# Attention with transposed scores: the maximum from a single-pass product, carried as a 97th row, queries spread by DMA

### What is the reference?

```python
h = layernorm(x) * (1 + ca) + sa
# attention: 32 heads, latent of 32 for keys and values, 64 rotary dimensions shared by all heads
q = rmsnorm(h @ wq_a.T, qln) @ wq_b.T              # per head: 64 nope + 64 rotary
ckv, k_pe = split(h @ wkv_a.T, [32])
kv = rmsnorm(ckv, kvln) @ wkv_b.T                  # per head: 64 nope keys + 128 values
scores = einsum('bqhd,bkhd->bhqk', q_full, k_full) * softmax_scale
attn = softmax(where(causal, scores, min), -1)
x = x + ga * (einsum('bhqk,bkhd->bqhd', attn, v) @ wo.T)
h = layernorm(x) * (1 + cb) + sb
x = x + gb * bitlinear(bitlinear(h, w_gate) * bitlinear(h, w_up), w_down)
```

### Which lines change?

The scores are computed transposed, with keys on partitions and the queries of one, two or four heads side by side as moving columns, in eleven units for a group of four heads. They come out as the attention-times-values product needs them, so nothing is transposed behind the exponential. The maximum has to be known before: a product of the high parts alone, in the old layout, is masked and reduced by VectorE, transposed (128 x 16), negated by ScalarE and sent by DMA into a 97th row of the queries, against which the keys have a row of ones. The causal mask is added by a bf16 product with the identity. The sums over keys are products of the probabilities with ones; their inverse is exp(-ln) on ScalarE and one Newton step on VectorE. Queries are produced with dimensions on partitions (32 dimensions of four heads), rotated and split there, and six DMAs of 256 KB a group spread them to 96 rows per head; each starts when the scores of two groups before have been computed. The work is ordered by a list for each group, and x is loaded again for the residual.

```diff
+S_UNITS = [(0, 0, 1), (0, 1, 1), (0, 2, 1), (0, 3, 1), (1, 0, 1), (1, 1, 1), (1, 2, 1), (1, 3, 1),
+           (2, 0, 2), (2, 2, 2), (3, 0, 4)]
+PE_GROUP = [("D", 0), ("D", 1), ("X", 0), ("S", 0), ("D", 2), ("S", 1), ("D", 3), ("S", 2), ("S", 3), ("S", 4),
+            ("X", 1), ("D", 4), ("S", 5), ("D", 5), ("G", 0), ("X", 2), ("S", 6), ("S", 7), ("D", 6), ("S", 8),
+            ("D", 7), ("S", 9), ("S", 10), ("D", 8), ("U", 0), ("D", 9), ("U", 1), ("U", 2), ("U", 3), ("M", 0),
+            ("V", 0), ("V", 1), ("V", 2), ("V", 3)]
...
@@ SyncE @@
+            def spread(dst, row, slot, done):
+                sp.dma_start(dst[row * HALF:(row + 1) * HALF, :, :].bitcast(F32),
+                             st[:, slot, :]).then_inc(done, 16)
...
+                for g in range(G):
...
+                    if g + 2 < G:
+                        sp.wait_ge(s_done, (u + 1) * N_S)
                         alone(sp)
+                        load_q(b, g + 2)
...
@@ ScalarE @@
+            def max_row(b, g, bank):
...
+                act.activation(mrow_sb[:], ps[0:HG * TC, bank, 0:P], ACT.Copy, scale=-1.0).then_inc(mrow_done, 1)
+                act.wait_ge(mrow_done, u + 1)
+                alone(act)
+                act.dma_start(qh[g % 2][QD:QD + 1, :, :].bitcast(F32), mrow_sb[:].bitcast(F32)).then_inc(m_in, 16)
...
+                act.activation(p_of(kc, h0, nh), ps_of(kc, nh, (g * N_S + i) % 3), ACT.Exp,
+                               scale=SCALE).then_inc(e_done, 1)
...
+                act.activation(r0[:], ps[:, SUM_BANK, :], ACT.Ln).then_inc(ln_done, 1)
+                act.wait_ge(ln_done, u + 1)
+                act.activation(r0[:], r0[:], ACT.Exp, scale=-1.0).then_inc(r0_done, 1)
...
@@ TensorE @@
+            def queries(g, a, bank):
...
+                pe.matmul(ps[:, bank, :], wq_sb[:, w * P:(w + 1) * P], qnT[:], start=True, stop=True).then_inc(qx_ps, 1)
...
+            def maxes(b, g, k, bank):
...
+                    m = pe.matmul(ps[:, bank, off:off + n], qh[g % 2][0:QD, h, qc * P:(qc + 1) * P], k_hi[0:QD, 0:n],
+                                  start=True, stop=True)
...
+            def scores(b, g, i):
...
+                if i == 0:
+                    pe.wait_ge(m_in, (u + 1) * 16)
+                    pe.wait_ge(qhi_in[g % 2], landed(b, g))
+                    pe.wait_ge(qlo_in[g % 2], landed(b, g))
...
+                pe.matmul(o, k_hi[0:QD + 1, k], hi[0:QD + 1, h0:h0 + nh, kc * P:], start=True, stop=False)
+                pe.matmul(ps_of(kc, nh, bank)[:, :, 0:P], mask[:, S - P:S],
+                          ident_b[:].unsqueeze(1).broadcast_to((P, nh, P)), start=False, stop=False)
+                pe.matmul(o, k_lo[0:QD, k], hi[0:QD, h0:h0 + nh, kc * P:], start=False, stop=False)
+                pe.matmul(o, k_hi[0:QD, k], lo[0:QD, h0:h0 + nh, kc * P:], start=False, stop=True).then_inc(s_done, 1)
...
+            def sums(b, g, kc):
...
+                    m = pe.matmul(ps[h * KVR:(h + 1) * KVR, SUM_BANK, kc * P:], ones[:], p_of(kc, h, 1)[:, 0, :],
+                                  start=(kc == 0), stop=(kc == TC - 1))
...
@@ VectorE @@
+            def maxes(b, g, k, bank):
...
+                    dve.tensor_tensor_reduce(ps[:, bank, off:off + n], ps[:, bank, off:off + n], mask[:, S - n:S],
+                                             1.0, NEG, ALU.add, ALU.max,
+                                             mt[:, h * TC + qc:h * TC + qc + 1]).then_inc(d_red, 1)
```

More of the change, by code:

```diff
@@ L207, in adaln_block @@
     kl_done = sem("kl_done")
[L208 to L214, removed]
-    s_done = sem("s_done")
[L216 to L223, removed]
+    qx_ps = sem("qx_ps")
+    rope = sem("rope")
+    rsum = sem("rsum")
+    hx_done = sem("hx_done")
+    ha_done = sem("ha_done")
+    lo_done = sem("lo_done")
+    lo_abs = sem("lo_abs")
+    qhi_in = [sem(f"qhi_in{i}") for i in range(2)]
+    qlo_in = [sem(f"qlo_in{i}") for i in range(2)]
+    d_done = sem("d_done")
+    d_red = sem("d_red")
+    mt_ps = sem("mt_ps")
+    mrow_done = sem("mrow_done")
+    m_in = sem("m_in")
+    s_done = sem("s_done")
+    e_done = sem("e_done")
+    sum_done = sem("sum_done")
+    ln_done = sem("ln_done")
+    r0_done = sem("r0_done")
+    norm = sem("norm")
     av_done = sem("av_done")
-    r_done = sem("r_done")
-    rsb_done = sem("rsb_done")
     ut_done = sem("ut_done")
@@ L465, in queries @@
                 act.wait_ge(su_wqps, i + 1)
[L466 to L467 removed]
+                for g in range(4):
+                    m = act.activation(wq_sb[:, (4 * i + g) * QW:(4 * i + g) * QW + P].rearrange("p (c h) -> p h c", h=HG),
+                                       ps[:, 3 - i, g * P:(g + 1) * P].rearrange("p (h c) -> p h c", h=HG), ACT.Copy)
+                m.then_inc(su_wqsb, 1)
             sums(0, gate_raw, 16)
@@ L688, in _, with q_sums, q_lows @@
         def _(pool):
[L689 to L697, removed]
-            def batch(b, with_next, first):
[L700 to L710, removed]
+            def q_sums(b, g, which):
+                u = b * G + g
+                if which == 0:
+                    pool.wait_ge(rope, u * 4 + 3)
+                    pool.tensor_tensor(st[:, 0, :], st[:, 0, :], st[:, 2, :], ALU.subtract).then_inc(rsum, 1)
+                else:
+                    pool.wait_ge(rope, u * 4 + 4)
+                    pool.tensor_tensor(st[:, 3, :], st[:, 3, :], st[:, 1, :], ALU.add).then_inc(rsum, 1)
+            def q_lows(b, g, which):
+                u = b * G + g
+                x_, hi = ((0, 2), (3, 1))[which]
+                pool.wait_ge(hx_done, u * 2 + which + 1)
+                pool.tensor_tensor(st[:, x_, :].bitcast(F32R), st[:, x_, :], st[:, hi, :],
+                                   ALU.subtract).then_inc(lo_done, 1)
+            def batch(b, with_next, first):
+                for g in range(G):
+                    if g + 2 < G:
+                        for which in range(2):
+                            q_sums(b, g + 2, which)
+                        for which in range(2):
+                            q_lows(b, g + 2, which)
                 for t in range(3):
@@ L713, in batch @@
                 if with_next:
-                    for p in range(7):
-                        rotate((b + 1) * H, p, p // 4, p % 4, p < 4)
+                    for g in range(2):
+                        for which in range(2):
+                            q_sums(b + 1, g, which)
+                        for which in range(2):
+                            q_lows(b + 1, g, which)
                 for t in range(TC):
@@ L719, in batch @@
                                        ALU.add).then_inc(y_done, 1)
-            for p in range(7):
-                rotate(0, p, p // 4, p % 4, p < 4)
+            for g in range(2):
+                for which in range(2):
+                    q_sums(0, g, which)
+                for which in range(2):
+                    q_lows(0, g, which)
             batches(pool, batch)
@@ new lines, in _, with high_abs, high_rot @@
+            act.preload_act_table_set("natural_log_exp_and_others")
+            def high_abs(b, g, bank):
+                u = b * G + g
+                act.wait_ge(qx_ps, u * 3 + 3)
+                if not (type(b) is int and b == 0 and g == 0):
+                    act.wait_ge(qhi_in[(g - 1) % 2], landed(b, g - 1))
+                act.activation(st[:, 4, :].bitcast(F32R), ps[:, bank, :], ACT.Copy).then_inc(ha_done, 1)
+            def high_rot(b, g, which):
+                u = b * G + g
+                act.wait_ge(rsum, u * 2 + which + 1)
+                x_, hi = ((0, 2), (3, 1))[which]
+                act.activation(st[:, hi, :].bitcast(F32R), st[:, x_, :], ACT.Copy).then_inc(hx_done, 1)
@@ new lines, in max_row @@
+            def max_row(b, g, bank):
+                u = b * G + g
+                act.wait_ge(mt_ps, u + 1)
+                if not (type(b) is int and b == 0 and g == 0):
+                    act.wait_ge(m_in, u * 16)
+                act.activation(mrow_sb[:], ps[0:HG * TC, bank, 0:P], ACT.Copy, scale=-1.0).then_inc(mrow_done, 1)
+                act.wait_ge(mrow_done, u + 1)
+                alone(act)
+                act.dma_start(qh[g % 2][QD:QD + 1, :, :].bitcast(F32), mrow_sb[:].bitcast(F32)).then_inc(m_in, 16)
@@ new lines, in exps, with inverse @@
+            def exps(b, g, i):
+                u = b * G + g
+                kc, h0, nh = S_UNITS[i]
+                act.wait_ge(s_done, u * N_S + i + 1)
+                act.activation(p_of(kc, h0, nh), ps_of(kc, nh, (g * N_S + i) % 3), ACT.Exp,
+                               scale=SCALE).then_inc(e_done, 1)
+            def inverse(b, g):
+                u = b * G + g
+                act.wait_ge(sum_done, u + 1)
+                if not (type(b) is int and b == 0 and g == 0):
+                    act.wait_ge(ut_done, u)
+                act.activation(r0[:], ps[:, SUM_BANK, :], ACT.Ln).then_inc(ln_done, 1)
+                act.wait_ge(ln_done, u + 1)
```

(209 more changed lines are left out.)

491 lines of the change are left out of this document (182 added, 309 removed), and 4 rows, old and new, of the table OUT_FILL.

### What did one profiled run look like?

How to read it: one execution, slowest core, us unless ns; L and a number is a source line. 1 busy time by engine, 2 the same in 40 slices (tenths; PEclk the granted TensorE clock), 3 DMA queues, 4 the chain that set the end, 5 groups by cost and what they waited for, 6 DMA issues and landing times.

```text
span 1165.5 us, 22669 instructions
## 1 busy us (share of the span) xinstructions
PE 1098.3 (94%) x6662; PEld 832.5 (71%) x6662; DVE 782.6 (67%) x2548; ACT 638.3 (55%) x1672; POOL 185.9 (16%) x422
## 2 busy tenths in 40 slices
PE   7769999998999999999898999999899999999897
PEld 1647777765877787774786887875687787875585
DVE  3768888756557888856445888875535888874522
ACT  0538887753224878762322787872423778783321
POOL 0021212101013222201003222200101322210101
PEclk9769999999999999999999999999899999999999
DMA  8911211201001000001001000000100100000000
GB/s 346 303 57 39 78 38 38 77 1 46 1 1 46 2 0 0 1 1 43 4 1 45 5 1 0 0 2 1 46 1 1 47 1 0 0 1 1 1 1 37
DMA packets 15751, 38.19 MB, mean 33 GB/s; under 512 B 2389, under 2 KB 4949, under 8 KB 14581
## 3 DMA queue, kind: packets, MB, share of 16 engines
q1 hardware_dynamic: 15672, 37.24, 9.2%
HBM read 32.99 MB, written 4.24 MB: 32 GB/s over the span
## 4 chain that ended last, share of the span: by engine, by line
PE 84%; DVE 5%; issue 2%; ACT 2%; POOL 0%; POOLq 0%; DVEq 0%; ACTq 0%
PE ps L1005 13%; PE ps L923 12%; PE ps L910 10%; PE ps L855 8%; PE ps L828 7%; PE ps L856 7%; PE ps L857 7%; PE ps L975 6%; PE ps L1026 6%; PE ps L839 4%; PE ps L294 2%; PE ps L938 1%; PE ps L948 1%; DVE ut_sb L1157 1%; PE ps L985 1%
## 5 line engine op out<-in xcount | busy, mean ns | idle before, releaser
L745 ACT ACTIVATE pr<-pr,stat 128x512 f32<-128x512 f32 (+3 forms) x512 | 281.5, 551 | 69.0 <-DVE stat L1103 69.0
L1097 DVE CUSTOM_DVE_ANT_0 pr<-ps,mask 128x512 f32<-128x512 f32 (+3 forms) x512 | 239.0, 489 | 53.5 <-PE ps L857 31.8
L855 PE MATMUL ps<-k_hi,q_hi 96*128 96x512 f32 (+3 forms) x512 | 187.4, 366 | 7.0 <-issue 3.6
L923 PE MATMUL ps<-ident,pr 128*128 128x128 f32 x1280 | 163.6, 275 | 2.8 <-ACT pr L745 2.8
L856 PE MATMUL ps<-k_lo,q_hi 96*128 96x512 f32 (+3 forms) x512 | 165.3, 323 | 0.0
L857 PE MATMUL ps<-k_hi,q_lo 96*128 96x512 f32 (+3 forms) x512 | 165.2, 323 | 0.0
L923 PEld LDWEIGHTS ps<-ident,pr 128*128 128x128 f32 x1280 | 143.5, 141 | 19.6 <-issue 16.1
L855 PEld LDWEIGHTS ps<-k_hi,q_hi 96*128 96x128 f32 x512 | 96.5, 189 | 67.5 <-issue 47.0
L760 ACT ACTIVATE pts<-ps 128x768 f32<-128x768 f32 (+1 forms) x128 | 108.6, 849 | 30.7 <-PE ps L923 30.7
L696 POOL TENSOR_TENSOR qs<-rot 128x128 f32<-128x128 f32 x128 | 58.4, 457 | 397.3 <-DVE rot L1074 397.0
L910 PE MATMUL ps<-g_sb,ut_sb 128*128 128x512 f32 x256 | 116.2, 594 | 0.0
(11 more groups left out here) (139 smaller groups left out, 1776.2 us busy)
## 6 DMA issues: line engine op xcount, KB each, us to landing
wo_g<-wo SPq DMA_DIRECT2D x8, 1024.0 KB, 4.6
x_sb<-x SPq DMA_DIRECT2D x4, 1024.0 KB, 5.7
out<-ut_sb SPq DMA_DIRECT2D x16, 256.0 KB, 2.0
gate_raw<-wg SPq DMA_DIRECT2D x1, 2752.0 KB, 23.7
up_raw<-wu SPq DMA_DIRECT2D x1, 2752.0 KB, 14.4
down_raw<-wd SPq DMA_DIRECT2D x1, 2560.0 KB, 18.4
stage<-wmod SPq DMA_DIRECT2D x2, 1024.0 KB, 6.5
stage<-wmod SPq DMA_DIRECT2D x1, 2048.0 KB, 12.2
```

Of the source, the lines that this page charges most:

```text
L745: m = act.activation(pp, pp, ACT.Exp, bias=stat[:, 8 + 4 * (x_ % 2) + qc:9 + 4 * (x_ % 2) + qc], scale=SCALE, accum_out=stat[:, 16 + 4 * ( ...
L855: pe.matmul(o, q_hi[0:QD, w % 2, q], k_hi[0:QD, 0:n], start=True, stop=False)
L923: m = pe.transpose(ps[:, 2 + off // 512, off % 512:off % 512 + P], pr[:, j % 2, P_OFF[qc] + kc * P:P_OFF[qc] + (kc + 1) * P], ident[:])
L1097: dve.tensor_tensor_reduce(pr[:, w % 2, P_OFF[qc]:P_OFF[qc] + n], ps[:, bank, off:off + n], mask[:, S - n:S], 1.0, NEG, ALU.add, ALU.max, ...
```

### How fast was the old version?

| | |
|---|---|
| median of three runs | 1165.0 us |
| span of the profiled execution | 1165.5 us |
| TensorE busy | 1098.3 us (94%) |
| VectorE busy | 782.6 us (67%) |
| ScalarE busy | 638.3 us (55%) |
| GpSimd busy | 185.9 us (16%) |
| HBM read, written | 32.99 MB, 4.24 MB |

### What was expected?

TensorE, busy throughout, was taken to set attention's pace: 61 us saved over 32 groups, less 19 us of stall and 10 us of longer start, leaves 32 us gained: 1133 us, range 1085 to 1185.

### What happened to the run time?

Change in run time: +30.1%.

The changed kernel takes 1516.12 us (median of four runs, 1514.59 to 1520.93) against 1164.65 us (the median of the kernel before with a fourth run): 1.3014 times the time before, 95% interval 1.2993 to 1.3036. The profiled execution is 1513.2 us long, its mean TensorE clock 0.83 of full speed.

A forecast was written before the change was run, and what follows sets the result against it.

The forecast's parts named there:

- if TensorE stays dense: Attention stage: condition on the 61 us gain over 32 groups, that TensorE works without gaps.
- 1.9 us gained a group: TensorE in attention, per four heads: 7.3 us of work off, 5.4 on; 61 us over 32 groups.
- the column rate: TensorE products in attention: a 512-column product advances 0.23 us; scores, maximum and mask were priced at this rate.
- the rounded shares of the chain: Old attention group of 19.77 us: whole-percent shares of the chain of waits, 1% taken as 0.36 us a group.
- 0.6 us of stall a group: Attention: waits expected from the DMA of the queries and the maximum's route, 19 us in all.
- the time between the buffer's release and the first need: Queries' DMA in attention: starts an estimated 5 us before the next maximum product wants the queries.
- The maximum's DMA at the 2.0 us of an output store: Maximum's route before the scores: its DMA set beside a 256 KB transfer that took 2.0 us.
- The rival of the prediction: Attention: loop of DMA and maximum not hidden, 3 us a group, 45 us slower, 1210 us; slower by over 0.2%: 0.25.
- 10 us for a longer start: Start of the kernel: a longer start, counted once as 10 us off the gain.
- VectorE and ScalarE: Attention: before the change busy 16.76 and 15.63 us of a 19.77 us group; VectorE to keep some 13 us.

### Why was the prediction wrong?

The forecast was 1133 us: 61 us of TensorE's work saved, less 19 us of stalls and 10 us of a longer start.

**The main cause.** Attention is slower because TensorE waits twice in every group of four heads for DMA, and because the idle time is followed by a stretch at half clock. Of the 31.02 us of a group, 4.67 are idle: about 3.1 us for the spread queries and 1.6 us for the maximum. A group without either wait takes 18.93 us at full clock, so the remaining 31.02 - 4.67 - 18.93 = 7.4 us are the price of a stretch of some 17 us at a clock of 0.50. With the six spreading DMAs left out from the third group of a batch on, and nothing of TensorE's work, the kernel took 1238.86 us instead of 1516.12: 277 of its 351 us of loss. With the DMAs kept and 29 needless products put into the waits, the clock of a group was 1.00 and the kernel took 1440.73 us.

Point by point:

- *"if TensorE stays dense"; 1.9 us gained a group.* This was the sum of TensorE's work: the transposes taken off, the maximum, mask and sums added. The direction was right, the size twice too large. Dense, a group takes 18.93 us against 19.77, 0.84 us less; attention without the spread is 171.0 us a batch against 178.8. The terms that were too small can be read in the timeline of the kernel without the spread, one unit of scores at full clock:

```profile
453.20 0.40 PE L951 MATMUL ps<-qh,k_hi 97*128 97x512 f32 x1
453.44 0.23 PE L952 MATMUL ps<-ident_b,mask 128*128 128x128 bf16 x1
453.48 0.48 PE L954 MATMUL ps<-qh,k_lo 96*128 96x512 f32 x1
453.80 0.39 PE L955 MATMUL ps<-ql,k_hi 96*128 96x512 f32 x1
454.03 0.34 PE L951 MATMUL ps<-qh,k_hi 97*128 97x384 f32 x1
```

  From start to start the unit takes 0.83 us. The mask's start to the next product's is only 0.04 us, but the product behind it holds 0.32 us instead of 0.23: the mask costs 0.13 us for 128 columns, where the column rate gave 0.06. By such starts the scores with mask are 8.5 us a group instead of 7.9, the maximum products 2.7 instead of 2.3, the sums 2.4 instead of 2.2, and a transpose of 0.2 us had been left out. The old group, too, was 19.77 us by its window and only 19.0 us by the rounded shares of the chain that the sum started from.
- *"0.6 us of stall a group".* This is the step that failed: the sum gave a group 0.6 us of waiting without a working, and 4.67 us were measured. The route of the queries was seen, and the time between the buffer's release and the first need was estimated well, at about 5 us (517.27 to 522.60). But the landing of all that had to come in those 5 us was not worked out. The six DMAs of 256 KB land one after another, about 2 us apart: at 521.4, 523.5, 525.6, 527.6, 529.7 and 531.6 us in the group read. The first three, the high parts, are what the first maximum product waits for; it starts 8.4 us after the first issue, so 3.1 us are missing. With the low parts left out, half of the traffic, that wait was still 2.8 us: the high parts alone make it, not what is queued behind. An earlier release of the buffer was not tried.
- *The maximum's DMA at the 2.0 us of an output store.* Its 8 KB took 9.4 us behind 1.5 MB of queries; 4.7 us with half of them, 1.8 us with none. The trace has its packets: issued at 520.81 us, none of them runs for 6.9 us, and then all 32, 16 of 512 bytes and 16 of 4, run between 527.76 and 528.15 us. The two views of the DMA queues, 520.81 to 527.70 us and 527.70 to 528.20 us (q1 is the queue of the spread, q10 that of the maximum; packets, MB, share of 16 engines):

```profile
q1 hardware_dynamic: 473, 0.87, 108.1%
...
q1 hardware_dynamic: 48, 0.07, 99.3%
q10 hardware_dynamic: 32, 0.01, 17.2%
```

  It counts as landed at 530.17 us, just behind the last spreading DMA issued before it (529.7). The Trainium skill, page "DMA: Bandwidth & Descriptors", section "Queues, rings and completion order", says that each DMA engine takes turns between its queues packet by packet. By that rule alone the small packets would have gone out among the large ones soon after the issue, and the trace does not agree: for 6.9 us only the other queue's packets ran. What held them is not shown.
- *The clock left out.* Every term of the sum was at full clock, and no term said what a wait does to the work behind it. That was the largest single item, 7.4 of the 11.25 us that a group lost. The rival of the prediction, 3 us of stall a group, put the kernel at 1210 us; 4.7 us at full clock would still have given about 1265 us. The Trainium skill, page "TensorE: Matmul & The Clock Gate", section "HAM oscillation — how this bites in real kernels", describes such a loop: a wait for DMA inside each turn lowers the clock each time, so the next turn starts slow. The trace agrees, with 0.50 from 525.68 us on in the group read; but behind a single wait of 2.78 us, with the low parts left out, the clock stayed at 1.00.
- *"10 us for a longer start", once.* The cost comes back in every batch. The feed-forward stage prepares the next batch's first two groups, with queries, split, maxima and their DMAs in its last third, and takes 121.0 us instead of 95.5. The timeline of the changed kernel shows TensorE waiting in it on VectorE's rotations and reductions; these are the three longest of seven such waits:

```profile
431.90 0.50 PE L1110 MATMUL ps<-h_hi,gate_w 128*128 128x512 f32 x1 [2.75 <-DVE st L1171]
...
448.91 0.50 PE L1110 MATMUL ps<-h_hi,gate_w 128*128 128x512 f32 x1 [3.51 <-DVE st L1171]
...
462.61 0.37 PE L938 MATMUL ps<-ident,mt 128*16 128x128 f32 x1 [2.29 <-DVE mt L1194]
```

  The seven are 12.7 us together. In the whole stage TensorE is idle for 24.9 us, against 6.7 us in the kernel before, and the clock is 0.89 instead of 0.96.
  This is 25.5 us in each of three batches, 77 us. It is why the kernel without the spread is still 6% slower than the kernel before: its first feed-forward stage starts 17.9 us later, three batches lose 77 us so, and three attention stages gain 23 us, which is the 71 us between the two spans. No run isolated it; it is read from the traces.
- *VectorE and ScalarE.* That they would not bind was right: 12.7 and 9.2 us in a dense group of 18.9 us, by the windows of the kernel without the spread.

### What carries over to other kernels?

Where TensorE is busy throughout, a change that takes a few per cent off its work is worth less than one wait that it brings: price each new wait as its own length and then work behind it at half clock (none to some 17 us of it here). For a DMA in a loop, write down when its buffer comes free, when the last of its issues goes out, when the last byte lands with all that is then in flight, and when the data is wanted; here 5.3 us were there and 8.4 us were needed. A small transfer on a critical path doesn't have the latency of a quiet moment, so look at what was issued ahead of it. Putting the small one first, or the large ones elsewhere in time, is what this suggests; no run here tried it.

### What was not expected of the hardware?

- Work that only fills a wait can pay: 29 more products a group made the kernel 75 us faster (1440.73 against 1516.12 us), since the clock stayed at 1.00.
- The slow stretch behind a wait has no fixed length. In the changed kernel, with waits of 3.1 and 1.6 us in a group, it was some 17 us in the group read. Behind a single wait of about 3 us it was 13.4 us in one group (the maximum's DMA left out), about 3 us in another and nothing in a third (both with the low parts left out, waits of 2.75 and 2.78 us). What decides it was not settled.
- An 8 KB transfer took 9.4 us beside 1.5 MB from another queue, and 1.8 us alone; its packets ran within 0.4 us, late and all together.
